# A last mirrored block of the attention weights rebuilt by VectorE and transfers, and the second half of each layer reordered

## The diff under test

The sixth mirrored block, (3, 2), is now turned from block (2, 3) by VectorE in squares and moved by 16 transfers, like the other five; GpSimd's copies and TensorE's transposes of it are gone. The staging places and targets of the five others are dealt out anew (`TURNED_TO`, `staged`). The tiles of the second half run in the order `SECOND`, in which those with products of their own (8 to 11) stand between those that are read from the mirrored blocks. Tiles without products take no PSUM pair. The norms of the next pass are made in four quarters, not in three parts, and the small jobs stand at other tiles. Cut to its core:

```diff
@@ -113,15 +113,14 @@
-BLOCKS = [(0, 2, 3, 1), (0, 1, 2, 3)]
+BLOCKS = [(0, 2, 3, 1)]
 MIRRORED = {(1, 0), (0, 2), (1, 2), (0, 3), (1, 3), (3, 2)}
-KEPT = (2, 3)
-KEPT_SLOT = 4
-TURNED = [(0, 1), (2, 0), (2, 1), (3, 0), (3, 1)]
-TURNED_TO = [3, 0, 2, 1, 3]
+SECOND = [0, 8, 9, 1, 10, 2, 11, 3, 4, 5, 6, 7, 12, 13, 14, 15]
+TURNED = [(0, 1), (2, 0), (2, 1), (3, 0), (3, 1), (2, 3)]
+TURNED_TO = [4, 0, 2, 1, 3, 0]
 TURNED_STEP = 16 * 16
@@ -138,7 +137,12 @@
     ih, k = n // KT % 2, n % KT
-    return n // PER, ih, BLOCKS[ih][k // TILES] * TILES + k % TILES
+    return n // PER, ih, SECOND[k] if ih else BLOCKS[0][k // TILES] * TILES + k % TILES
+def behind(y, js):
+    return PER * y + KT + max(SECOND.index(j) for j in js) + 1
@@ -172,19 +176,13 @@
-def kept_upto(n):
-    return sum(block_of(m, q) == KEPT for m in range(n + 1) for q in range(2))
-QUARTERS = [(0, 1), (2,), (3,)]
-L2_START = [6, 8, 10, 12, 14, 23, 25, 27]
-OUT_STEP = [10, 12, 14, 16, 18, 26, 28, 30, 31]
-def halves_of(i):
-    return [2 * q + r for q in QUARTERS[i] for r in range(R)]
+L2_START = [6, 8, 10, 12, 14, 17, 19, 21]
+OUT_STEP = [8, 10, 12, 14, 16, 19, 21, 23, 25]
+def halves_of(q):
+    return [2 * q + r for r in range(R)]
@@ -192,13 +190,17 @@
     if 1 <= y < NL:
-        items += [("rd", y, 1)] if t == 0 else [("qt", y, 3)] if t == 2 else [("rd", y, 2)] if t == 4 else []
+        items += [("rd", y, 2)] if t == 1 else [("qt", y, 3)] if t == 2 else [("rd", y, 3)] if t == 4 else []
     if y + 1 < NL:
-        items += [("qt", y + 1, (t - 23) // 3)] if t in (23, 26) else [("rd", y + 1, 0)] if t == 28 else []
+        items += [("rd", y + 1, 0)] if t == 29 else [("rd", y + 1, 1)] if t == 31 else []
+    if y < NL and t == 28:
+        items.append(("z", y, 0))
     if y < NL and hosted(y) is not None:
         items += [("ra", hosted(y), 0)] if t == 5 else [("rb", hosted(y), 0)] if t == 6 else []
-        if t in OUT_STEP and not KT <= t < PER - 1:
+        if t in OUT_STEP:
             items.append(("oo", hosted(y), OUT_STEP.index(t)))
+        if t - 1 in L2_START:
+            items.append(("lg", hosted(y), L2_START.index(t - 1)))
     return items
@@ -208,17 +210,10 @@
         items.append(("z", y - 1, 1))
-    if y < NL and t == 24:
-        items.append(("z", y, 0))
-    if y < NL and hosted(y) is not None:
-        if t in OUT_STEP and KT <= t < PER - 1:
-            items.append(("oo", hosted(y), OUT_STEP.index(t)))
-        if t - 1 in L2_START:
-            items.append(("lg", hosted(y), L2_START.index(t - 1)))
-        if t in L2_START:
-            items.append(("pt", hosted(y), L2_START.index(t)))
-    if y + 1 < NL and t == 30:
-        items.append(("qt", y + 1, 2))
+    if y < NL and hosted(y) is not None and t in L2_START:
+        items.append(("pt", hosted(y), L2_START.index(t)))
+    if y + 1 < NL and t in (26, 29, 31):
+        items.append(("qt", y + 1, (26, 29, 31).index(t)))
     return items
@@ -226,7 +221,7 @@
     for n in range(NT + 3):
-        order += ([("e", 0, n)] if n < NT else []) + turns_first(n) + turns_last(n)
+        order += ([("e", 0, n)] if n < NT and on_tensor(n) else []) + turns_first(n) + turns_last(n)
     return order
@@ -331,7 +326,7 @@
-            return stash if k == 3 or (y, k) == (0, 0) else slots[:, (4, 2, 1, None, 4)[k]]
+            return stash if k == 4 or (y, k) == (0, 0) else slots[:, (3, 2, 1, 3, None, 4)[k]]
@@ -466,16 +461,16 @@
                 to = slots[:, TURNED_TO[k]]
-                sp.wait_ge(S["turn_done"], turned_upto(PER * y + (3, 7, 7, 11, 11)[k]))
+                sp.wait_ge(S["turn_done"], turned_upto(behind(y, range(8, 12)) - 1 if k == 5 else PER * y + (3, 7, 7, 11, 11)[k]))
                 if k == 0 and y >= 1:
-                    sp.wait_ge(S["p_ready"], PER * (y - 1) + KT + 8)
+                    sp.wait_ge(mirror_sent[5], TURNED_STEP * y)
                 elif k == 1 and y >= 1:
-                    sp.wait_ge(S["p_ready"], PER * (y - 1) + KT + 4)
-                elif k in (2, 3):
+                    sp.wait_ge(S["p_ready"], PER * y)
+                elif k == 5:
+                    sp.wait_ge(S["p_ready"], behind(y, range(4)))
+                elif k >= 2:
                     sp.wait_ge(mirror_sent[k - 1], TURNED_STEP * (y + 1))
-                elif k == 4:
-                    sp.wait_ge(S["p_ready"], PER * y + KT)
                 if k == 3:
@@ -812,25 +806,23 @@
                 y, ih, j = tile_of(n)
+                if not on_tensor(n):
+                    return
                 pair = pair_free(("e", 0, n))
...
                     for part in ("xnl_pool", "xnl_dve"):
-                        pe.wait_ge(S[part], 4 * y + {0: 2, 8: 3, 12: 4}[j])
+                        pe.wait_ge(S[part], 4 * y + {0: 1, 8: 3, 12: 4}[j])
                 for q in range(2):
-                    J, Q = block_of(n, q)
                     if turned(n, q) is not None:
                         continue
-                    if (J, Q) in MIRRORED:
-                        pe.wait_ge(S["kept_done"], kept_upto(PER * y + KT + 11))
-                        for t in range(TILES):
-                            last = tr(psum[:, pair + q, t * P:(t + 1) * P], slots[:, KEPT_SLOT, t, (j % TILES) * P:(j % TILES + 1) * P], ident[:])
-                        continue
+                    if ih == 0 and j == 0 and q == 1:
+                        for part in ("xnl_pool", "xnl_dve"):
+                            pe.wait_ge(S[part], 4 * y + 2)
                     i0 = ih * IHALF + q * CHUNK
...
                                      XNH[:, r, i0:i0 + CHUNK], XNL[:, r, i0:i0 + CHUNK], r == 0, r == 1)
-                if on_tensor(n):
-                    last.then_inc(S["e_mm"], 1)
+                last.then_inc(S["e_mm"], 1)
@@ -995,12 +986,8 @@
                 y, ih, j = tile_of(n)
-                pair = PAIR["e", 0, n]
-                act.wait_ge(S["e_mm"], energies_upto(n))
                 if n >= 2:
                     act.wait_ge(S["pl_ready"], n - 1)
-                    if kept_upto(n - 2):
-                        act.wait_ge(S["kept_done"], kept_upto(n - 2))
                     act.wait_ge(S["turn_done"], turned_upto(n - 2))
@@ -1011,18 +998,14 @@
                     return
+                pair = PAIR["e", 0, n]
+                act.wait_ge(S["e_mm"], energies_upto(n))
                 if turned(n, 0) is not None:
...
                     return
-                mirrored = [block_of(n, q) in MIRRORED for q in range(2)]
-                if mirrored[0] == mirrored[1]:
-                    a(pexp[:, n % 2], psum[:, pair:pair + 2, :], ACT.Copy if mirrored[0] else ACT.Exp,
-                      accum_out=zsum[:, ih, j:j + 1]).then_inc(S["p_ready"], 1)
-                else:
-                    a(pexp[:, n % 2, 0:CHUNK], psum[:, pair, :], ACT.Copy, accum_out=zsum[:, 2, j:j + 1])
-                    a(pexp[:, n % 2, CHUNK:2 * CHUNK], psum[:, pair + 1, :], ACT.Exp, accum_out=zsum[:, ih, j:j + 1]).then_inc(S["p_ready"], 1)
+                a(pexp[:, n % 2], psum[:, pair:pair + 2, :], ACT.Exp, accum_out=zsum[:, ih, j:j + 1]).then_inc(S["p_ready"], 1)
@@ -1034,7 +1017,7 @@
                 if h % 2 == 0:
-                    act.wait_ge(mirror_sent[3], TURNED_STEP * (h // 2 + 1))
+                    act.wait_ge(mirror_sent[4], TURNED_STEP * (h // 2 + 1))
                 if h >= 1:
@@ -1226,7 +1209,7 @@
                 gz_ = gz[:, 8 * i:8 * i + 8]
-                dve.wait_ge(S["p_ready"], PER * y + KT + 8 * (i + 1))
+                dve.wait_ge(S["p_ready"], behind(y, range(8 * i, 8 * i + 8)))
                 tt(gz_, zsum[:, 0, 8 * i:8 * i + 8], zsum[:, 1, 8 * i:8 * i + 8], ALU.add).then_inc(S["gz_step"], 1)
@@ -1266,28 +1249,26 @@
                         dve.wait_ge(S["t_filled"], pairs_before(NG))
-                    elif y == 0 and k == 3:
+                    elif y == 0 and k == 4:
                         dve.wait_ge(mirror_sent[0], TURNED_STEP)
...
                             dve.wait_ge(y0_stored[i], 16 * (NG // 4))
-                    elif k == 0:
-                        dve.wait_ge(S["e_mm"], energies_upto(PER * y - 1))
-                    elif k == 1:
-                        dve.wait_ge(S["p_ready"], PER * (y - 1) + KT + 8)
+                    elif k in (0, 1):
+                        dve.wait_ge(S["p_ready"], behind(y - 1, range(4, 8)))
                     elif k == 2:
-                        dve.wait_ge(S["p_ready"], PER * (y - 1) + KT + 4)
+                        dve.wait_ge(S["p_ready"], behind(y - 1, range(4)))
                     elif k == 3:
+                        dve.wait_ge(mirror_sent[0], TURNED_STEP * (y + 1))
+                    elif k == 4:
                         dve.wait_ge(S["x_pool"], 4 * y)
                         dve.wait_ge(S["x_dve"], 4 * y)
-                    else:
-                        dve.wait_ge(mirror_sent[0], TURNED_STEP * (y + 1))
```

(66 more changed lines are left out.)

## What the kernel has to compute

```python
def _L1_conv_ref(x, gamma):
    R = 2
    B, C, H, W = x.shape
    h, w = (H // R, W // R)
    xs = x.reshape(B, C, h, R, w, R).transpose(0, 1, 3, 5, 2, 4).reshape(B, C * R * R, h, w)
    hw = h * w
    q = xs.reshape(B, C * R * R, hw)
    energy = jnp.einsum('bci,bcj->bij', q, q)
    d = jnp.sqrt(jnp.diagonal(energy, axis1=1, axis2=2))
    energy = energy / (d[:, :, None] * d[:, None, :])
    attn = jax.nn.softmax(energy, axis=-1)
    out = jnp.einsum('bcj,bij->bci', q, attn).reshape(B, C * R * R, h, w)
    out = gamma * out + xs
    ...
```

## Where the time went without the edit

| what | value |
|---|---|
| median of 3 runs | 2689.47 us (2686.38 to 2693.49) |
| profiled execution | 2686.33 us, span 2684.6 us |
| TensorE matmul (PE) busy | 2548.5 us, 95% |
| TensorE weight load (PEld) busy | 1813.2 us, 68% |
| VectorE (DVE) busy | 1451.5 us, 54% |
| ScalarE (ACT) busy | 1232.9 us, 46% |
| GpSimd (POOL) busy | 446.9 us, 17% |
| transfers of the queue of the kernel | 86.55 MB, 16.2% of the 16 engines' span |

### Profiler output for the unedited kernel

How to read it: one execution, slowest core, us unless ns; L and a number is a source line. 1 busy time by engine, 2 the same in 40 slices (tenths; PEclk the granted TensorE clock), 3 DMA queues, 4 the chain that set the end, 5 groups by cost and what they waited for, 6 DMA issues and landing times. The chain is left out here.

```text
span 2684.6 us, 34009 instructions
## 1 busy us (share of the span) xinstructions
PE 2548.5 (95%) x12584; PEld 1813.2 (68%) x12584; DVE 1451.5 (54%) x2307; ACT 1232.9 (46%) x2022; POOL 446.9 (17%) x415
## 2 busy tenths in 40 slices
PE   8999999999999999888999989989999998998998
PEld 7765556555665556434878768768787877776776
DVE  3355624563456624555356666665454655755743
ACT  3233443344334442345464654644655545555553
POOL 3110011100110010001011341341110213412401
PEclk9999999999999999987999999999999999999999
DMA  3000000000000000300402202204234041031141
GB/s 94 20 24 18 19 24 24 24 13 24 24 25 20 8 16 16 79 5 13 68 12 37 43 1 40 40 17 91 51 63 63 1 63 17 2 62 32 24 72 32
DMA packets 428930, 88.71 MB, mean 33 GB/s; under 512 B 343008, under 2 KB 428768, under 8 KB 428768
## 3 DMA queue, kind: packets, MB, share of 16 engines
q1 hardware_dynamic: 428768, 86.55, 16.2%
HBM read 27.78 MB, written 16.78 MB: 17 GB/s over the span
## 5 line engine op out<-in xcount | busy, mean ns | idle before, releaser
L1483 DVE TENSOR_TENSOR pg<-pexp,pg 128x1024 fp32r<-128x1024 f32 x256 | 318.2, 1243 | 501.3 <-ACT pg L1031 501.3
L1199 DVE TENSOR_REDUCE mpart<-psum 128x2 f32<-128x1024 f32 (+1 forms) x288 | 335.7, 1166 | 374.0 <-PE psum L626 297.2
L975 ACT ACTIVATE prob<-psum 128x1024 f32<-128x1024 f32 (+1 forms) x288 | 282.1, 982 | 438.4 <-PE psum L658 304.8
L519 PE MATMUL psum<-pg,t_planes 128*128 128x512 f32 x1024 | 412.4, 403 | 19.8 <-DVE stash L1294 18.3
L1031 ACT ACTIVATE pg<-pexp 128x1024 fp32r<-128x1024 f32 x256 | 271.7, 1061 | 331.3 <-PE psum L521 330.3
L520 PE MATMUL psum<-pg,t_planes 128*128 128x512 f32 x1024 | 406.6, 397 | 0.0
L521 PE MATMUL psum<-pg,t_planes 128*128 128x512 f32 x1024 | 406.5, 397 | 0.0
L519 PE MATMUL psum<-xn_planes 128*128 128x512 f32 x640 | 259.9, 406 | 18.0 <-DVE stash L1246 10.4
L519 PE MATMUL psum<-planes,w2h 128*128 128x512 f32 x576 | 261.8, 455 | 0.0
L520 PE MATMUL psum<-xn_planes 128*128 128x512 f32 x640 | 252.4, 394 | 0.0
L521 PE MATMUL psum<-xn_planes 128*128 128x512 f32 x640 | 252.4, 394 | 0.0
(11 more groups left out here) (231 smaller groups left out, 4127.1 us busy)
## 6 DMA issues: line engine op xcount, KB each, us to landing
kept<-kept SPq DMA_DIRECT2D x496, 64.0 KB, 2.3
kept<-stash SPq DMA_DIRECT2D x144, 64.0 KB, 2.3
xin<-in_x SPq DMA_DIRECT2D x32, 256.0 KB, 3.2
obuf<-in_x SPq DMA_DIRECT2D x32, 256.0 KB, 2.8
after_layer<-obuf SPq DMA_DIRECT2D x32, 256.0 KB, 2.2
xt_a<-after_layer SPq DMA_DIRECT2D x4, 1024.0 KB, 8.2
xt_b<-after_layer SPq DMA_DIRECT2D x4, 1024.0 KB, 10.5
out_x<-xt_a SPq DMA_DIRECT2D x16, 256.0 KB, 3.0
```

The source lines that it names most:

```text
L519: mm(o, wh, xh, start=start, stop=False)
L975: a(prob[:, e % 4, :, w0:], psum[:, exp_bank(g, i):exp_bank(g, i) + 2, w0:], ACT.Exp).then_inc(S["exp_done"], 1)
L1199: red(mpart[:, 2 * tp:2 * tp + 2, kc], psum[:, bank:bank + 2, 0:width], AX.X, ALU.max).then_inc(S["s_drained"], 1)
L1483: tt(Pl[:, n % 2], pexp[:, n % 2], Ph[:, n % 2].bitcast(F32), ALU.subtract).then_inc(S["pl_ready"], 1)
```

## A guess before measuring

TensorE, 95% busy, was taken to set the pace. Gains of 11, 6 and 16 us, together 33 us, less 6 us added back, gave 27 us less: 2662 us, range 2645 to 2688.

## On the chip

Run time went up by 4.4%.

The kernel after takes 2807.34 us (median of 4 runs, 2804.3 to 2810.08) against 2687.93 us for the kernel before on the same chip. The ratio is 1.044 (95% interval 1.0427 to 1.0453): 4.4% slower, 119 us. The profiled execution has a span of 2808.4 us, 124 us more than before.

A forecast was written before the change was run, and what follows sets the result against it.

The forecast's parts named there:

- The fifth mirror: Before the accumulator is emptied: must now land by then, with some 3 us to spare in layers that host nothing.
- late mirrors in every layer: Both mirrors about 4 us late per layer, TensorE waiting: 64 us against 33 gained, 2720 us; chance of slower 0.07.
- The sixth mirror: Second half of each layer: 16 transfers, about 11 us plus 2.3 us to land, wanted after 14 us; just fits.
- the 32 groups of transposes: TensorE's rebuilding of the sixth mirrored block: four transposes displace the next product by about 0.36 us; removal saves 11 us.
- The accumulator emptied under energies: Middle of each layer: two energy tiles of 2.8 us cover nearly all of 18.3 us of waits; 16 us gained.
- 33 us of gains: On TensorE: 11 us from transposes removed, 6 us from idling ahead of them, 16 us from waits at the accumulator.
- 6 us: Added back for VectorE's transposes, the sixth mirror, the fifth mirror's tighter landing and the norms by quarters together.
- the 22 us counted for them: TensorE's waits: 16 us for the emptied accumulator, 6 us as half of the 11.4 us idled ahead of the transposes.
- The norms by quarters: Before the next layer's first energies: a chain of VectorE, ScalarE and GpSimd, costed only within the 6 us added back.

## Review

### Why the prediction was wrong

The forecast was 27 us faster; the kernel became 119 us slower.

**What it left out is the main cause.** The change also gave new places to the pieces of layer 2 that four of the eight attention passes host, and the prediction had no term for that. Before, the gate products of a piece stood one tile after its transpose, behind that tile's apply, and the output products came two to three tiles later. After, the gate products stand ahead of the apply, and the output products come one tile later. Each link needs ScalarE's high part and VectorE's or GpSimd's low part, and these engines take them in their own order, behind the parts of the attention tile. TensorE waits 72.9 us behind GpSimd's low part (32 times) and 34.0 us behind VectorE's (24 times). With these pieces alone put back the kernel took 2693.5 us, 113.8 us less; moved alone in the kernel before they cost 110.9 us. The two measurements agree: this is some 112 of the 137.9 us that lie between the kernel after (2807.3 us) and the one in which these pieces, the fifth mirror and the scale rows were all undone (2669.4 us).

**Part of it is clock.** Behind these waits products are 0.43 us apart instead of 0.23, the granted level is 1.2 GHz instead of 2.4, and the mean over the span is 0.965 against 0.982. By these means 0.035 of 2808.4 us is 98 us and 0.018 of 2684.6 us is 48 us, so as an estimate up to 50 us of the difference is slower clock, beside 89 us more of waits. The Trainium skill, page "TensorE: Matmul & The Clock Gate", section "HAM oscillation — how this bites in real kernels", prices throttled time at itself times (1 - 1.2/2.4), one half. The trace agrees: the step between products nearly doubles, from 0.23 to 0.43 us. The prediction counted waits at their own length only.

**The fifth mirror was expected in time with some 3 us to spare; it was late.** The forecast had no term for a backlog of the one transfer queue. In fact the queue was behind by then: the mirrors follow one another at 13.3 us each, and the one whose staging place the emptied accumulator needs had moved from fourth to fifth place. VectorE stood 8.7 us for it in one pass, and TensorE 21.0 us over the four passes without hosted pieces. With that block sent as one transfer the kernel took 26.5 us less. The alternative that the prediction named, late mirrors in every layer, had the right mechanism in half of the passes, but it put 64 us and 2720 us on it and did not reach the measured time.

**The sixth mirror fitted**, as forecast, except once. ScalarE's copies that read it and the first mirror wait 13.7 us for TensorE and for a transfer only once, 0.5 us at 2773.53 in the last pass. GpSimd's copies and the 32 groups of transposes are gone.

**The accumulator emptied under energies: right.** The forecast was that two tiles' energy products would cover the copies that empty it at the middle of a pass. The 18.3 us of waits are gone wherever the mirror is not late, and with the fifth mirror sent as one transfer they are gone in all eight passes.

**The scale rows were not costed.** The rows that scale a pass's first half moved too. They stood ahead of the apply, directly behind the factors that VectorE makes, and TensorE waited 21.2 us in 8 waits of 2.65 us.

**The net gain was sized too high, because what comes with it was sized too low.** With the pieces put back, the fifth mirror as one transfer and the scale rows behind the apply, the kernel took 2669.4 us, 17.4 us less than before, where the sum had 33 us of gains less 6 us. In that kernel TensorE's waits add up to 76.2 us against 88.7 before. The waits for the accumulator and ahead of the transposes, 29.7 us, are gone, more than the 22 us counted for them, but 17.2 us of others came in their place, net. The norms by quarters, which were part of the 6 us, alone hold TensorE 8.5 us in 4 waits behind the normalised positions (7.4 us in the kernel after), where the kernel before has no such wait. The mean clock is 0.979 against 0.982, by the same estimate as above up to 8 us. The new waits lie in the second halves of the passes, where the small jobs now stand closer together; that this is their cause was not tried.

### What to carry to other kernels

When a diff moves small jobs between the tiles of a software pipeline, cost each of them first: write down for each link which engine makes it, what stands ahead of it in that engine's own order, and how many microseconds of the bounding engine's work lie between producer and consumer. Here the gate products stood one apply closer to the transpose and the output products one to two tiles closer to the gate products. Over 32 pieces that cost 112 us, while only a saving of 27 to 33 us was looked at. A transfer queue that is served in order has to be read from its first backlog, not from the moment when the last input is ready. A wait of TensorE costs more than its length where the clock falls behind it.

### What the runs showed of the hardware

Two waits of TensorE of 2.0 and 1.9 us, 10 us apart and with products between them, were each followed by some products at 1.2 GHz (0.43 us apart); the hosting half that holds them had a mean clock of 0.96 where the kernel before had 1.00. It does not follow from the length of one wait alone: in the same half, behind a wait of 1.86 us at 1529.91, the products stayed 0.23 us apart, and so they did in the kernel before behind a wait of 1.75 us at 1899.25.

GpSimd's low part of 128x512 took 1.33 us by the median in the kernel before and 1.79 us in the kernel after, with the same shapes (before, then after; ns min/median/max):

```profile
L1604 POOL TENSOR_TENSOR gl<-ug,gh x32: 1299/1333/1814, 1464.5 to 2502.9; 128x512 fp32r<-128x512 f32 x32
L1574 POOL TENSOR_TENSOR gl<-ug,gh x32: 1784/1788/1803, 1476.6 to 2592.9; 128x512 fp32r<-128x512 f32 x32
```

It goes by what VectorE does beside it. In the kernel after all 32 started while VectorE made the low part of the attention tile and ran beside it for 0.65 to 0.67 us. In the kernel before 28 ran beside it for at most 0.19 us and took 1.30 to 1.34 us; the 4 that ran beside it for 0.67 us took 1.81 us. It came with the places of the pieces: 1.33 us again with them put back in the kernel after, 1.79 us with them moved in the kernel before. As an estimate, 32 times 0.46 us makes 15 us of the 72.9 us that TensorE waited behind this part. In the other order VectorE is the slower one: its low part of 128x1024 took 2.07 us at 1499.70, started 0.31 us after an operation of GpSimd of 1.29 us, and 1.23 us where it started first. No run changed only the overlap.
